# Attention: edge scores, softmax weights and weighted sums in one loop over pairs of groups

**Profiler page.** How to read it: one execution, slowest core, us unless ns; L and a number is a source line. 1 busy time by engine, 2 the same in 40 slices (tenths; PEclk the granted TensorE clock), 3 DMA queues, 4 the chain that set the end, 5 groups by cost and what they waited for, 6 DMA issues and landing times. The chain is left out here.

```text
span 6769.5 us, 105522 instructions
## 1 busy us (share of the span) xinstructions
PE 3912.5 (58%) x23087; PEld 3154.1 (47%) x23088; DVE 3774.2 (56%) x9252; ACT 1425.9 (21%) x3668; POOL 3686.4 (54%) x3791
## 2 busy tenths in 40 slices
PE   5757777777779833333344444444317765666666
PEld 4545555555557533333333222222206654556666
DVE  7836666666679333433344444444467774444443
ACT  5714444444410110000002000000003322111111
POOL 0016665666631027777751777777604435777773
PEclk9957888888889655556666555555558885665567
DMA  3028777777744112222213888888844432222221
GB/s 98 4 76 238 234 228 230 231 232 234 230 118 102 32 39 52 52 52 52 52 41 118 271 276 267 269 272 268 215 94 132 129 101 62 59 59 59 59 59 44
DMA packets 906170, 920.65 MB, mean 136 GB/s; under 512 B 329848, under 2 KB 744650, under 8 KB 905994
## 3 DMA queue, kind: packets, MB, share of 16 engines
q1 hardware_dynamic: 754906, 542.66, 29.2%
q0 software_dynamic: 138544, 371.96, 17.7%
q10 hardware_dynamic: 12672, 5.51, 0.4%
HBM read 678.28 MB, written 241.47 MB: 136 GB/s over the span
## 5 line engine op out<-in xcount | busy, mean ns | idle before, releaser
L1224 POOL DMA_INDIRECT sum_rows<-table,sum_idx x1664 | 1573.8, 946 | 832.7 <-issue 505.6
L1503 POOL DMA_INDIRECT edges_kv<-kv,edges_idx x896 | 933.6, 1042 | 464.7 <-issue 269.9
L933 POOL DMA_INDIRECT by_src<-edges_rows,edges_pos x832 | 865.1, 1040 | 542.6 <-ACT edges_rows L781 289.1
L1300 DVE TENSOR_TENSOR a_acc<-a_acc,sum_p_sum 128x128 f32 x1664 | 475.3, 286 | 768.8 <-PE sum_p_sum L1336 761.0
L1336 PE MATMUL sum_p_sum<-sum_hot,sum_rows 128*128 128x128 f32 x1664 | 387.9, 427 | 663.3 <-DMA sum_rows<-table,sum_idx 663.3
L706 PE MATMUL edges_p_attr<-k_wekv,edges_attr 128*128 128x256 f32 x1664 | 577.1, 508 | 270.1 <-ACT edges_rows L781 270.1
L1336 PEld LDWEIGHTS sum_p_sum<-sum_hot,sum_rows 128*128 128x128 f32 x1664 | 359.9, 329 | 691.3 <-issue 691.3
L1582 DVE TENSOR_TENSOR edges_kv<-edges_kv,edges_ekv 128x1024 f32<-128x1024 f32 x224 | 264.8, 1223 | 627.1 <-DMA edges_kv<-kv,edges_idx 627.1
L1336 PE MATMUL sum_p_sum<-sum_hot,sum_msg 128*128 128x128 f32 x1664 | 386.3, 427 | 371.2 <-ACT sum_msg L1246 371.2
L706 PEld LDWEIGHTS edges_p_attr<-k_wekv,edges_attr 128*128 128x128 f32 x1664 | 411.4, 260 | 347.7 <-ACT edges_rows L781 276.3
L1336 PEld LDWEIGHTS sum_p_sum<-sum_hot,sum_msg 128*128 128x128 f32 x1664 | 360.5, 329 | 392.7 <-issue 392.7
(11 more groups left out here) (368 smaller groups left out, 7917.2 us busy)
## 6 DMA issues: line engine op xcount, KB each, us to landing
edges_ekv<-by_src SPq DMA_DIRECT2D x112, 1024.0 KB
v<-edges_kv SPq DMA_DIRECT2D x112, 512.0 KB, 4.0
sum_vv<-v SPq DMA_DIRECT2D x112, 512.0 KB, 3.9
edges_attr<-in_attr128T SPq DMA_DIRECT2D x104, 512.0 KB
edges_near<-h_in SPq DMA_DIRECT2D x832, 48.0 KB
sum_rows<-by_src SPq DMA_DIRECT2D x112, 264.0 KB, 3.0
edges_src_b<-rel SPq DMA_DIRECT2D x112, 256.0 KB
edges_dst_b<-dst SPq DMA_DIRECT2D x104, 256.0 KB
```

Of the source, the lines that this page charges most:

```text
L933: nc.gpsimd.indirect_dma_start(Dr.by_src0, bass.IndirectOffsetOnAxis(pos[:, q, j:j + 1], 0), rows[:, q % 2, j, :], None).then_inc(scattere ...
L1224: nc.gpsimd.indirect_dma_start(rows[:, q, j, :], None, Dr.table, bass.IndirectOffsetOnAxis(idx[:, q, j:j + 1], 0)).then_inc(fetched[q], 16)
L1300: nc.vector.tensor_tensor(out=window, in0=window, in1=p_sum[:, j // 4, j % 4, :], op=ALU.add).then_inc(added, 1)
L1503: nc.gpsimd.indirect_dma_start(kv[:, q, j, :], None, Dr.kv, bass.IndirectOffsetOnAxis(idx[:, q, j:j + 1], 0)).then_inc(fetched[q], 16)
```

**Timings so far.**

| | before |
|---|---|
| median of three runs | 6759.02 us |
| the profiled execution's own time | 6770.77 us |
| its span in the profile | 6769.5 us |
| busy VectorE (DVE) | 3774.2 us, 56% |
| busy GpSimd (POOL) | 3686.4 us, 54% |
| busy TensorE (PE) | 3912.5 us, 58% |
| busy ScalarE (ACT) | 1425.9 us, 21% |
| mean granted TensorE clock, share of full speed | 0.672 |
| HBM read, written | 678.28 MB, 241.47 MB |

**Task.**

```python
q = (x @ Wq).reshape(n, H, HD)[src]
k = (x @ Wk).reshape(n, H, HD)[dst]
v_nodes = (x @ Wv).reshape(n, EH, HD)
v = v_nodes[dst]
ek = (edges @ Wek).reshape(-1, H, HD)
ev = (edges @ Wev).reshape(-1, EH, HD)
attn = jnp.einsum('ehd,ehd->eh', q, (k + ek) * scale) @ W_exp
mx = jax.ops.segment_max(attn, src, num_segments=n)
ex = jnp.exp(attn - mx[src])
denom = jax.ops.segment_sum(ex, src, num_segments=n)
attn = ex / denom[src]
agg = jax.ops.segment_sum(attn[:, :, None] * (v + ev), src, num_segments=n)
out = (v_nodes - agg).reshape(n, EH * HD) @ W_out
```

**Patch.** One function, `attention`, takes the place of the three stages. A step of it treats a pair of groups: while the scores of pair n are made, pair n-1 goes through softmax and sums. The maximum is a running one per node, by scans over the two groups with a carry from pair to pair; when it rises for the node that crosses into the pair, the sums held for that node are scaled. Values stay on chip. The buffers lie partly in the place of the node features `K.x`, which are stored to memory ahead of the loop and loaded back after it. The one-hot matrices of the sums move from VectorE to ScalarE (Abs, then Relu), the product of value and weight moves from GpSimd to VectorE. `p_sum` has one buffer where it had two, the edge rows `ekv` two where they had four. The scratch tables for values, logits and exponentials are gone.

```diff
@@ nodes_before_attention @@
+            nc.sync.dma_start(Dr.x.rearrange("(b p) d -> p b d", p=P), K.x[:]).then_inc(x_kept, 16)
...
@@ attention_edges, softmax_weights, weighted_sums: replaced by attention @@
+def attention(nc, K, Dr, s):
     L = 4
     C = G // 2
+    W = D + H
+    CH = 2 * G
+    NP = NG2 // 2
+    kv, ekv = s.sb("kv", [P, L, G, 2 * D]), s.sb("ekv", [P, 2, G, 2 * D])
+    hot = s.sb("hot", [P, 2, G, P])
+    of_x, of_base, of_key = K.x[:].rearrange("p b d -> p (b d)"), K.base[:], K.srt_f[:]
+    values = of_x[:, 0:L * G * D].rearrange("p (l j d) -> p l j d", l=L, j=G)
+    prod = of_x[:, L * G * D:(L + 1) * G * D].rearrange("p (j d) -> p j d", d=D)
+    wv = of_x[:, (L + 1) * G * D:(L + 1) * G * D + G * W].rearrange("p (j w) -> p j w", w=W)
...
+    p_q, p_sum = s.ps("p_q", [P, 2, C, D]), s.ps("p_sum", [P, C, 256])
+    p_t, p_l, p_w, p_few = s.ps("p_t", [P, 512]), s.ps("p_l", [P, 512]), s.ps("p_w", [P, 512]), s.ps("p_few", [P, 512])
...
         @block.sync
+            def load_gaps(t, r):
+                for of, to, n in ((0, 0, P), (P, P, 8)):
+                    tiles = Dr.gap16[:, bass.ds(t * 2 * GE + of, 2 * GE)].rearrange("a (c e) -> (a c) e", e=P)[:, 0:n]
+                    for head in range(H):
+                        nc.sync.dma_start(gap[head::H, r, to:to + n], tiles).then_inc(gap_landed[r], 16)
+            def step(n, r, left):
+                for h in range(2):
+                    g = 2 * n + h
+                    sp.wait_ge(kv_ready, 2 * g + 2)
                     sp.sem_inc(tick, 1)
+                    load_rows(g + 2, h)
+                    if left > 1 or h == 0:
+                        sp.wait_ge(shot_ready, g + 2)
+                        sp.sem_inc(tick, 1)
+                        load_sources(g + 3, 1 - h)
+                    if h == 0:
+                        sp.wait_ge(best_ready, 2 * n + 2)
+                        sp.sem_inc(tick, 1)
+                        load_gaps(n + 1, 1 - r)
...
         @block.gpsimd
+                if again:
+                    pool.wait_ge(prod_ready, 2 * g - 4)
                     pool.sem_inc(tick, 1)
+                    pool.wait_ge(kv_ready, 2 * g - 6)
...
         @block.scalar
+            def wipe(k):
+                act.wait_ge(added, k + 1)
+                nc.scalar.copy(p_sum[:, :, 0:W], none.broadcast_to([P, C, W])).then_inc(wiped, 1)
...
+            def one_hots(t, h):
...
+                for j in range(G):
+                    ins = nc.scalar.activation(hot[:, h, j, :], K.lane[:], ACT.Abs, scale=-1.0, bias=K.srt_rel[:, bass.ds((2 * t + h) * G + j, 1)])
+                ins.then_inc(off_ready, 1)
+                act.wait_ge(off_ready, 2 * t + h + 1)
+                nc.scalar.activation(hot[:, h], hot[:, h], ACT.Relu, scale=-1.0, bias=K.ones[:, 0:1]).then_inc(hot_ready, 1)
...
+            def step(n, i, r, edges, weighed, older, ahead):
+                t = n - 1
+                if weighed:
+                    scores(2 * n - 1, 1)
+                if ahead > 0:
+                    numbers(2 * n + 3, (2 * r + 3) % L, i + r if weighed else None)
+                if older:
+                    wipe(4 * t - 1)
+                if weighed:
+                    carries(t)
+                if ahead > 1:
+                    numbers(2 * n + 4, (2 * r + 4) % L, i + 1)
+                if edges:
+                    scores(2 * n, 0)
+                if weighed:
+                    exponents(t)
+                    wipe(4 * t)
+                    weights(t, 0)
+                    one_hots(t, 0)
+                    wipe(4 * t + 1)
+                    one_hots(t, 1)
+                    weights(t, 1)
+                    wipe(4 * t + 2)
...
         @block.vector
+            def ends_of_tiles(t, i, r):
+                dve.wait_ge(gap_landed[r], (i + 1) * 256)
+                dve.sem_inc(tick, 1)
+                nc.vector.tensor_reduce(out=borders[:, 0:1], in_=gap[:, r, 0:P], axis=AX_X, op=ALU.min).then_inc(border_ready, 1)
+                nc.vector.tensor_reduce(out=borders[:, 1:2], in_=gap[:, r, 1:P + 1], axis=AX_X, op=ALU.min).then_inc(border_ready, 1)
+                dve.wait_ge(mixed, 2 * t + 4)
+                nc.vector.tensor_tensor_scan(out=ends[:, 0:P], data0=gap[:, r, 0:P], data1=p_l[:, 0:P], initial=-FAR, op0=ALU.add, op1=ALU.max).then_inc(scanned, 1)
+                nc.vector.tensor_tensor_scan(out=ends[:, P:2 * P][:, back], data0=gap[:, r, 1:P + 1][:, back], data1=p_l[:, 0:P][:, back], initial=-FAR,
+                                             op0=ALU.add, op1=ALU.max).then_inc(scanned, 1)
+                dve.wait_ge(rows_ready, t + 1)
+                dve.wait_ge(border_ready, 2 * t + 2)
+                nc.vector.tensor_tensor(out=spots[:, HEAD:TAIL + 1, :], in0=chunk_of[:].unsqueeze(1).broadcast_to([P, 2, CH]),
+                                        in1=borders[:].unsqueeze(2).broadcast_to([P, 2, CH]), op=ALU.mult).then_inc(spots_ready, 1)
+                dve.wait_ge(scanned, 2 * t + 2)
+                nc.vector.tensor_tensor(out=spots[:, TOP:BOTTOM + 1, :], in0=chunk_of[:].unsqueeze(1).broadcast_to([P, 2, CH]),
+                                        in1=ends[:, P - 1:P + 1].unsqueeze(2).broadcast_to([P, 2, CH]), op=ALU.mult).then_inc(spots_ready, 1)
...
+            def largest(t, r):
+                dve.wait_ge(carried, t + 1)
+                nc.vector.tensor_tensor_scan(out=best, data0=gap[:, r, 0:P], data1=p_l[:, 0:P], initial=carry[:, 0:1], op0=ALU.add, op1=ALU.max).then_inc(best_ready, 1)
+                dve.wait_ge(best_ready, 2 * t + 3)
+                nc.vector.tensor_tensor_scan(out=best[:, back], data0=gap[:, r, 1:P + 1][:, back], data1=best[:, back], initial=carry[:, 1:2],
+                                             op0=ALU.add, op1=ALU.max).then_inc(best_ready, 1)
+                dve.wait_ge(best_ready, 2 * t + 4)
+                dve.wait_ge(w_turned, t + 1)
+                nc.vector.tensor_tensor(out=weight, in0=p_l[:, 0:P], in1=best, op=ALU.subtract).then_inc(shifted, 1)
+                nc.vector.tensor_scalar(drop[:], run[:, r, 0:1], best[0:H, 0:1], 0.0, ALU.subtract, ALU.min).then_inc(drop_ready, 1)
...
+                sums = K.sums[:, bass.ds(blk[0], 1), 0:D].rearrange("p a (h d) -> p (a h) d", h=H)
+                nc.vector.tensor_tensor(out=sums, in0=sums, in1=factor[:].unsqueeze(2).broadcast_to([P, H, HD]), op=ALU.mult).then_inc(scaled, 1)
+                den = K.sums[:, bass.ds(blk[0], 1), D:W].rearrange("p a h -> p (a h)")
+                nc.vector.tensor_tensor(out=den, in0=den, in1=factor[:], op=ALU.mult).then_inc(scaled, 1)
...
+                nc.vector.tensor_tensor(out=wv[:, :, 0:D].rearrange("p j (h d) -> p j h d", d=HD), in0=values[:, 2 * r + h].rearrange("p j (h d) -> p j h d", d=HD),
+                                        in1=wv[:, :, D:W].unsqueeze(3).broadcast_to([P, G, H, HD]), op=ALU.mult).then_inc(wv_ready, 1)
...
+            def step(n, i, r, edges, weighed, older, more):
+                t, of = n - 1, 1 - r
+                when = i if r else i - 1
+                if edges:
+                    hots(2 * n + 1, n, 1)
+                    keys(n, i, r, 0)
+                if older:
+                    add(t - 1, 4 * t - 2)
+                if edges:
+                    add_values(r, 0)
+                if weighed:
+                    ends_of_tiles(t, when, of)
+                if edges:
+                    products(2 * n, 2 * r, 0)
+                if older:
+                    add(t - 1, 4 * t - 1)
+                if weighed:
+                    runs_of_tiles(t, of)
+                if edges:
+                    products(2 * n, 2 * r, 1)
+                    scores(2 * n, 0)
+                if weighed:
+                    largest(t, of)
+                if edges:
+                    keys(n, i, r, 1)
+                if weighed:
+                    diagonal(t)
+                if edges:
+                    add_values(r, 1)
+                if weighed:
+                    fade_sums(t, of)
+                if edges and more:
+                    hots(2 * n + 2, n + 1, 0, of)
+                if weighed:
+                    weigh(t, of, 0)
+                if edges:
+                    products(2 * n + 1, 2 * r + 1, 0)
+                if weighed:
+                    add(t, 4 * t)
+                if edges:
+                    products(2 * n + 1, 2 * r + 1, 1)
+                    scores(2 * n + 1, 1)
+                if weighed:
+                    add(t, 4 * t + 1)
+                    weigh(t, of, 1)
...
         @block.tensor
+            def step(n, edges, weighed, older):
+                t = n - 1
+                if weighed:
+                    scores(2 * n - 1, 1)
+                if edges:
+                    blk = blocks_of(2 * n)
+                    queries(2 * n, 0, blk, 0)
+                if weighed:
+                    mixes(t, 1)
+                if edges:
```

(128 more changed lines are left out.)

444 lines of the change are left out of this document (146 added, 298 removed).

**Effect.** Run time went up by 2.4%.

The changed kernel takes 6918.05 us, the median of eight runs (6913.81 to 6922.06), where the kernel before takes 6758.86 us over its eight. The ratio is 1.0237 with a 95% interval of 1.0225 to 1.0248, so it is slower by 159 us.

A forecast was written before the change was run, and what follows sets the result against it. Fetches (21.6 us a step) and VectorE (20.6 us busy) were put about equal, with 5 to 8 us of waits: about 28 us. 57.5 steps make 1610 us, plus 30 is 1640 against 1860: 6540 us, range 6340 to 6780.

The forecast's parts named there:

- The stretch and its length before: Three attention stages before the change: from about 3680 to 5540 us, 1860 us together, the score loop to about 4920 us.
- VectorE's work in a step: Fused loop, each pair of groups: score work 10.3 us, four adds, two products, about 5 us small operations; 20.6 us busy.
- I put 5 to 8 us on these waits: Fused loop, each step: VectorE's waits for TensorE, the buffer wipe and the one-hots add 5 to 8 us, making about 28 us.
- The reason given for the waits: With one sum buffer, adds wait for TensorE and wipes for adds; ScalarE's one-hots, some 4.5 us twice a step, precede sums.
- TensorE needs 15 to 19 us of it, by the clock, and isn't the limit: Fused loop: TensorE's work takes 15 to 19 us of the step of about 28 us, so it does not bound it.
- The way to the other side: Fused loop: TensorE, ScalarE, VectorE run in series several times a step; 34 us a step, 6880 us; slower had chance 0.20.
- The reload of the node features: Around the fused loop: start, end and reload of the node features together take 30 us.
- The 482 ns that the prediction took from the nearest row of before: One-hots on ScalarE: eight activations, at most 0.48 us each.

**Why the prediction was wrong.**

It forecast 6540 us, 220 us faster, and the change made the kernel 159 us slower (6918.05 against 6758.86 us, ratio 1.0237). Most of its terms held. The one that failed, the waits in a step, decides the sign.

- **The stretch and its length before: right.** It put the three attention stages at 1860 us; by the trace they take about 1855, and the new loop starts at the same place.
- **VectorE's work in a step: right.** It estimated 20.6 us of busy time for each pair of groups. In the changed kernel VectorE was busy for 1107 of 1960 us, 19.6 us of each step of 34.8.
- **"I put 5 to 8 us on these waits": the step that failed.** VectorE waits 14.7 us a step, and with the small gaps between instructions the step takes 34.8 us and not 28. 57.5 steps at 34.8 us instead of 28 are 390 us more, and 6540 and 390 us make 6930, the measured time within 12 us.
- **The reason given for the waits: half right.** It said that each add waits for TensorE, and 618.7 us of VectorE's idle time are adds waiting for the sums there. But it laid this to the single sum buffer and to the one-hots on ScalarE. With the second pass of the one-hots left out the kernel took 6920.86 us, no less, and in its trace with both passes TensorE waited for one-hots once, 3.7 us. With two buffers in turn, and the sums narrowed by six per cent to make room, it took 6878.88 us, 39 us less, of which the narrower sums were put at some 35 (an estimate; they weren't run alone).
- **"TensorE needs 15 to 19 us of it, by the clock, and isn't the limit": true as a sum and the wrong question.** TensorE was busy for 1076 of 1960 us, 19 us a step, the top of what was allowed for. But it takes its work in program order, and the work that VectorE wanted next often stood behind work that nobody wanted yet.
- **The way to the other side was in the prediction.** "The chain TensorE, ScalarE, VectorE runs in series several times a step and a step takes 34 us, for 6880 us" comes near the 34.8 us and the 6918.05 us measured, though it has no word of the order of work on TensorE, which makes the chain that long. Slower got a chance of 0.20 in all, while the 5 to 8 us of waits, on which the rest stood, were a guess that no row measured.

**The main cause** is the order of work on TensorE. With three groups of matmuls moved (the third add's sums ahead of queries, the fourth's ahead of the border rows, the fade factor's ahead of the other group's queries) and no other edit, the kernel took 6569.82 us: 348 us less than the changed kernel, and 0.9718 of the kernel before (0.9702 to 0.9734). A step fell from 34.8 to 28.5 us. So the fused loop in this order is some 190 us faster than the three stages, and the order in which it was written cost 348. The granted clock rose a little with it, from 0.52 to 0.54, which may be up to 1.0 of the 6.3 us a step. One of the moves alone, the matmul of the fade factor ahead of the other group's queries, gave 116 us with the clock unchanged; the other 232 us, by difference, go with the two moves of the sums. The Trainium skill (TensorE: Matmul & The Clock Gate, The mechanism) says that matmuls start and end in program order and are never reordered; the trace agrees: the matmuls that spread the fade factor, 0.59 us of work, had their input at 4608.29 us and began at 4611.68, behind a group of queries (1.71 us) and a mix (0.79 us) that stand ahead of them in the program.

**A second part is the time of the sums themselves.** The granted clock in the loop was 0.52. Before, it was 0.51 in the score loop and 0.80 in the stage of the sums, where TensorE was busy for 291 of 380 us. So the sums left the stretch with the high clock. Four tiles take 2.18 us in the loop, and took 1.19 us in the fast parts of the stage before:

```profile
5202.55 1.19 PE L1873 MATMUL sum_p_sum<-sum_wv,sum_hot 128*128 128x136 f32 x8 [0.22 <-issue]
```

The mean record of such a matmul went from 348 to 453 ns. With the sums in bf16 they took 0.67 us and the kernel 6669.65 us, 248 us less. If that gain is scaled from the 6.0 us that a step lost to the 4.0 us that the clock adds, the clock's price is about 165 us, as much as the whole loss of 159. This is an estimate: no run here changed the clock alone, and the gain need not be linear. The reorder shows that the clock isn't needed to explain the loss, since with the clock nearly as low the loop was faster than the stages before.

**Small terms.** The reload of the node features held VectorE for 9.1 us once. The 126 MB of traffic saved are not seen in the time: the DMA engines, busy for 0.86 of the score loop, were at 0.46 in the new one, GpSimd was idle for half of it, and VectorE waited only 15.1 us for fetched rows.

What stays open is what holds the remaining 28.5 us step. Two buffers on top of the reorder gave 29 us (6541.14 us), no more than the narrower sums were put at, and VectorE's idle time ahead of the adds stayed at 402 us (404 with the reorder alone). The trace shows the chain of reduction, transpose, queries, mix and sums, 7.3 us, ahead of one add. With the order mended the one-hots on ScalarE also come last ahead of the first sums, 0.35 us behind the weighted values, so a next step would have to deal with them. An order of VectorE's own work made to fit the chain wasn't tried.

**What to carry to other kernels.**

When stages are fused into one loop, add up not only each engine's busy time but, for each point where the fullest engine takes something from another, what stands ahead of it in the other engine's program order. Put what the fullest engine needs next first, and fill in behind it with work that is wanted later. Before a second buffer is added, look whether the next producer waits for the first one: here the producer waited for another chain, and the time came back at the next add. And when a dense stage of matmuls is fused with a sparse one, ask what its matmuls cost at the clock of the sparse one: here 2.18 us for 1.19.

**What the runs showed of the hardware.**

- The fused loop, with TensorE busy for 1076 of 1960 us, was granted 0.52 of full speed, the lower level (1.2 GHz) for nearly the whole stretch; the stage of the sums before, busy for 291 of 380 us, was granted 0.80. With the order mended TensorE was busy for 979 of 1540 us at 0.54, and with two buffers on top for 961 of 1540 us at 0.58. So the busy share alone doesn't order these clocks.
- The issue of an indirect DMA on GpSimd rose from 1042 to 1137 ns on average, with single ones of 2.24 us (at 4608.02) and more. In the changed kernel's trace from 3760 to 5560 us, 173 of 827 issues took over 1.1 us, and every one of them overlapped one of VectorE's adds or products of 128x1024 elements with all operands in SBUF (L1671, L1676, L1768). Of the 533 that overlapped none, not one took so long, the ones beside SyncE's 16 small loads among them. No run took these operations away, so the cause is read from the coincidence. GpSimd had time to spare, so it cost nothing here.
- Eight activations of 128x128 on ScalarE took 2.44 us back to back, 305 ns each, though the record of one reads 387 ns. The 482 ns that the prediction took from the nearest row of before was an upper bound.
